# Order of the vector engine's work in a round of the gated update of a graph network

### Which function is being tuned?

```python
for i in range(NUM_STEPS):                      # 3 steps
    m = h @ W[i]
    msg = edge_weight[:, None] * m[src]
    agg = jax.ops.segment_sum(msg, dst, num_segments=n_nodes)
    h = _gru_cell(agg, h, w_ih, w_hh, b_ih, b_hh)

def _gru_cell(m, h, w_ih, w_hh, b_ih, b_hh):
    gi = m @ w_ih.T + b_ih;  gh = h @ w_hh.T + b_hh
    gi_r, gi_z, gi_n = jnp.split(gi, 3, axis=-1);  gh_r, gh_z, gh_n = jnp.split(gh, 3, axis=-1)
    r = jax.nn.sigmoid(gi_r + gh_r)
    z = jax.nn.sigmoid(gi_z + gh_z)
    n = jnp.tanh(gi_n + r * gh_n)
    return (1.0 - z) * n + z * h

x = _layernorm(x + gru(x), axis=-1)             # the last line of the network
```

### What does the change do?

DVE's list in a round is put in another order. `gated` and `pre` of the new tile (t) move from the end of the round to the place behind `add` of the tile before it (t-1). `skip` (t-3) moves from ahead of `add` to behind `pre`; `moments` (t-3), `scale_msgs` (t+2) and `averages` (t-3) follow. No instruction is added or taken away. The line of semaphores `out_there`, which ScalarE and DVE both raised, becomes two, one for each of them (`copied_out`, `skipped`), and the waits on it name the one that the item needs.

```diff
                     diff(at(time - 1))
                     sum_msgs(at(time + 1))
                     mix(at(time - 1))
-                    skip(at(time - 3))
                     spreads(at(time - 4))
                     add(at(time - 1))
+                    gated(at(time))
+                    pre(at(time))
+                    skip(at(time - 3))
                     moments(at(time - 3))
                     scale_msgs(at(time + 2))
                     averages(at(time - 3))
-                    gated(at(time))
-                    pre(at(time))
...
+        copied_out, skipped = Line(g, "rows_copied_out", kept), Line(g, "skip_added", normed)
...
+        def out_there(item):
+
+            return skipped if item.final else copied_out
...
                     h_there.this(pe, item)
-                    out_there.back(pe, item, 2)
+                    if item.n >= 2:
+                        out_there(order[item.n - 2]).this(pe, order[item.n - 2])
...
-                    out_there.inc(nc.scalar.copy(row_buf(item), back_ps[:, item.n % 2]), item)
+                    copied_out.inc(nc.scalar.copy(row_buf(item), back_ps[:, item.n % 2]), item)
...
-                    out_there.inc(nc.vector.tensor_tensor(row_buf(item), flat(residual(item)), back_ps[:, item.n % 2],
+                    skipped.inc(nc.vector.tensor_tensor(row_buf(item), flat(residual(item)), back_ps[:, item.n % 2],
                                                           ALU.add), item)
```

More of the change, by code:

```diff
@@ L2322, in gru_pass @@
             "msgs_scaled", "a_turned", "a_summed", "i_product", "pre_there")]
-        r_prod, z_prod, n_prod, r_there, z_there, gated_there, new_there, diff_there, mixed_there, h_there, back, \
-            out_there = [Line(g, n, order) for n in (
+        r_prod, z_prod, n_prod, r_there, z_there, gated_there, new_there, diff_there, mixed_there, h_there, back = [Line(g, n, order) for n in (
                 "r_product", "z_product", "n_product", "r_there", "z_there", "gated_there", "new_there", "diff_there",
-                "mixed_there", "h_new_there", "back_there", "out_there")]
+                "mixed_there", "h_new_there", "back_there")]
+        copied_out, skipped = Line(g, "rows_copied_out", kept), Line(g, "skip_added", normed)
         stats_there, mv_there, var_there, out_scaled = [Line(g, n, normed) for n in (
@@ L2404, in load_rows @@
                             before = rows_in_items[p - IN]
-                            (out_there if before.final else h_turned).this(sp, before)
+                            (skipped if before.final else h_turned).this(sp, before)
                         rows_there.inc(sp.dma_start(flat(residual(item)), rows_of(g.x3, item)), item)
@@ L2409, in load_rows @@
                         if before.final:
-                            out_there.this(sp, before)
+                            skipped.this(sp, before)
                         else:
@@ L2430, in keep_rows @@
                     if item is not None and not item.final:
-                        out_there.this(sp, item)
+                        copied_out.this(sp, item)
                         if not item.slot and item.t == TILES - 1:
@@ L2656, in moments @@
                         return
-                    out_there.this(v, item)
+                    skipped.this(v, item)
                     s = stats_there.at(item) % 4
@@ L2769, in gru_pass @@
                      pre_there, r_prod, z_prod, n_prod, r_there, z_there, gated_there, new_there, diff_there,
-                     mixed_there, h_there, back, out_there, stats_there, mv_there, var_there, out_scaled, rstd_there,
+                     mixed_there, h_there, back, copied_out, skipped, stats_there, mv_there, var_there, out_scaled, rstd_there,
                      shift_there):
```

### What does the profiler show before the change?

The page is one execution under the profiler, slowest core; times in us unless marked ns, Lnnn a source line. Parts: engine busy times, 40 slices in busy tenths (PEclk is TensorE's granted clock), DMA queues, the critical chain, the costliest instruction groups (busy, mean ns, idle before and its releaser), DMA issues. The chain is left out here.

```text
span 9013.8 us, 103898 instructions
## 1 busy us (share of the span) xinstructions
PE 4996.8 (55%) x19115; PEld 3416.6 (38%) x19115; DVE 4954.5 (55%) x18195; ACT 2964.6 (33%) x6054; POOL 5082.6 (56%) x5084
## 2 busy tenths in 40 slices
PE   6545551009666444444433843830089988888664
PEld 5444440006566333333433532520045544433332
DVE  3756661004577221224557337359967777878755
ACT  3022220001355101113420100148856655555422
POOL 0035554767677776776776556555566632221577
PEclk9977775555677555555555555555599999999887
DMA  7133342222588111117741231235556654454322
GB/s 212 37 120 116 116 116 89 53 54 78 135 202 197 29 22 20 22 27 194 164 112 43 70 105 44 69 122 191 187 180 204 201 172 159 158 158 140 116 74 63
DMA packets 773325, 1030.43 MB, mean 114 GB/s; under 512 B 214814, under 2 KB 417523, under 8 KB 772294
## 3 DMA queue, kind: packets, MB, share of 16 engines
q1 hardware_dynamic: 549558, 766.04, 26.9%
q0 software_dynamic: 138560, 158.70, 9.8%
q10 hardware_dynamic: 84944, 103.00, 3.6%
HBM read 567.39 MB, written 472.53 MB: 115 GB/s over the span
## 5 line engine op out<-in xcount | busy, mean ns | idle before, releaser
L1012 PE MATMUL pass_sum_ps<-pass_sums,pass_carry 1*128 1x129 f32 (+2 forms) x1960 | 739.8, 479 | 47.7 <-ACT pass_sums L1028 47.7
L999 PE MATMUL pass_sum_ps<-pass_scaled,pass_same 128*128 128x136 f32 (+1 forms) x784 | 278.4, 474 | 870.9 <-DVE pass_carry L983 697.8
L1028 ACT COPY pass_sums<-pass_sum_ps 128x129 f32<-128x129 f32 (+2 forms) x980 | 241.4, 246 | 1561.6 <-PE pass_sum_ps L1012 1535.7
L999 PE MATMUL pass_sum_ps<-pass_rowbuf,pass_same 128*128 128x129 f32 (+1 forms) x1176 | 420.2, 475 | 430.0 <-DMA pass_rowbuf<-hid_a,pass_stage_gather 286.4
L2487 PE MATMUL pass_gate_ps<-pass_node_h,w_hid 128*128 128x512 f32 x1176 | 613.6, 648 | 42.2 <-ACT pass_new L2520 42.2
L481 PE MATMUL pass_look_ps<-pass_hist_sb,pass_oh_t 98*125 98x256 f32 x1600 | 444.9, 427 | 342.3 <-DVE pass_junk_lo L525 341.9
L1298 ACT ACTIVATE pass_x_sb<-pass_y,pass_ln_shift,pass_ln_rstd 128x128 f32<-128x128 f32 x1176 | 482.5, 480 | 443.6 <-POOL pass_ln_shift L1290 437.7
L2708 POOL DMA_INDIRECT pass_msgs<-h,slot_ref x392 | 406.6, 1037 | 321.7 <-PE pass_turn_ps L1245 165.1
L1012 PEld LDWEIGHTS pass_sum_ps<-pass_sums,pass_carry 1*128 1x128 f32 x1960 | 487.6, 308 | 242.5 <-issue 118.8
L579 POOL DMA_INDIRECT rec_dst<-pass_rec_stage,pass_place x200 | 238.6, 1193 | 588.0 <-issue 316.0
L934 POOL DMA_INDIRECT agg_dst<-pass_sums,pass_stage_scatter x392 | 409.7, 1045 | 267.7 <-issue 138.3
(11 more groups left out here) (285 smaller groups left out, 15305.2 us busy)
## 6 DMA issues: line engine op xcount, KB each, us to landing
h<-pass_rows_out SPq DMA_DIRECT2D x294, 256.0 KB
pass_agg<-agg_dst SPq DMA_DIRECT2D x196, 272.0 KB
pass_xin<-in_x_dram SPq DMA_DIRECT2D x196, 256.0 KB
x<-pass_x_sb ACTq DMA_DIRECT2D x196, 256.0 KB
pass_xin<-x SPq DMA_DIRECT2D x196, 256.0 KB
pass_rows_in<-x SPq DMA_DIRECT2D x196, 256.0 KB
h_turned<-pass_node_new SPq DMA_DIRECT2D x196, 256.0 KB
pass_node_h<-h_turned SPq DMA_DIRECT2D x196, 256.0 KB
```

The costliest lines, as they stand in the source:

```text
L999: nc.tensor.matmul(sum_ps[:, u, 0:wide], same[:, half, u, :], scaled[:, half, u, 0:wide], start=True, stop=False)
L1012: ins = nc.tensor.matmul(sum_ps[:, u, 0:wide], carry[0:1, half, u, :], prev, start=False, stop=True)
L1028: ins = nc.scalar.copy(sums[:, half, u, 0:wide], sum_ps[:, u, 0:wide])
```

### What were the times without the change?

| what | value |
|---|---|
| median of 3 runs | 9015.04 us (9014.32 to 9031.69) |
| the profiled execution, its own time | 9015.5 us |
| its span | 9013.8 us |
| PE / DVE / ACT / POOL busy in the whole span | 55% / 55% / 33% / 56% |

### What was expected?

Bound differs by stage: TensorE full in step 0, no engine full in step 1, GpSimd setting the pace late in step 2. Terms +29 - 15 - 12 + 17 = +19 us gave 9034 us, range 9000 to 9070 us.

### What happened to the run time?

Slower: a run takes 0.61% more time than it did.

The changed kernel takes 9080.93 us (median of 4 runs, 9072.94 to 9083.35). The kernel before took 9023.37 us in the runs beside it (9014.32 to 9035.26). The ratio is 1.0061, with a 95% interval of 1.0045 to 1.0077: slower by 0.6%, and beyond the forecast range.

A forecast was written before the change was run, and what follows sets the result against it.

The forecast's parts named there:

- Step 0: TensorE full; its turn of the messages starts about 0.6 us later in 49 slot tiles, +29 us.
- Step 1: Two final tiles per five-round group regain tanh wait, later turn takes about as much; 45 groups at -0.3 us, -15 us.
- Lone node rounds: Step 2's 18 lone node rounds have no weights to wait for; 0.7 us gained each, -12 us.
- First slot rounds: Step 2 slot rounds: turn starts later, behind pre, skip, moments and weights; +1.1 us for some 15 rounds, +17 us.
- The term of 1.1 us: Step 2 slot rounds: turn starts near 8463.2 instead of 8462.13, +1.1 us a round.
- The rest of step 2: Late in step 2 GpSimd sets the pace; the slot-round loss was counted only until then, with no later term.
- The strongest way to the other side: Step 1's groups win the whole tanh wait of both final tiles, 1.6 us each: 72 us, time near 8977 us.

### Why was the prediction wrong in size, though right in direction?

**The main cause.** The change made the kernel 0.6% slower (9080.93 us against 9023.37 us) because it put the message weights behind the new tile's gate in DVE's list, and TensorE's turn of the messages, which stands ahead of all its next products, waits for the weights. With the weights alone put back ahead of the gate, and all else as changed, the kernel took 8975.38 us, 0.53% less than the kernel before (ratio 0.9947). With the old order and the weights alone moved last it took 9062.26 us (1.0037). The split of the semaphores alone gave 9026.50 us (0.9999).

**How far off.** The forecast was 9034 us, +19 us on 9015.04 us. In the runs beside the changed kernel the kernel before took 9023.37 us, so 8.3 us of the 46.9 us by which the forecast was off are the base, and the other 38.6 us are the change: +57.6 us measured, three times what was forecast. Most of that lies in two steps, the gain of step 1 (19 us) and the last rounds of step 2 (13 us).

**Step 0: right.** The forecast said that TensorE is full there, and that the later turn costs 49 slot tiles 0.6 us each, 29 us. From the first slot tile of step 0 to its 49th it became 30.3 us longer (641.85 to 672.19 us), and the turn's wait for the weights rose by 30.4 us (15.4 to 45.8 us). The edges of the step added 2.9 us.

**Step 1: the step that failed most.** The forecast had 45 groups of five rounds, each with two tiles of the last step, at -0.3 us, written as -15 us (it is -13.5): DVE's wait for ScalarE's tanh, filled by work that now stands behind the early gate, less about as much for the late turn. Measured is +4.1 us. The sign of the two effects was right, but the late turn ate all of the gain. DVE's wait for tanh fell from 164.5 to 86.2 us, and a new wait of 58.4 us rose at the gate, for products that start after the turn. With the weights ahead of the gate that wait was 9.9 us, and step 1 took 43.8 us less than before (1006.39 against 1050.20 us). So with the weights out of the way the early gate is worth about 1 us a group, and the late turn costs a little more than that (47.9 us, from 1006.39 to 1054.27 us); the mis-sized term is the balance of the two, +0.1 us a group where the forecast left -0.3. With the weights between `pre` and skip, also behind the gate, step 1 took 1048.71 us, with 56.3 us at the gate. In the old order the late weights alone cost nothing in step 1 (1048.06 us): the two moves are not to be added up. With the gate in its old place DVE waited only 10.8 us there for products.

**Lone node rounds: right in kind, too large.** In the 18 rounds of node tiles alone the forecast gave 0.7 us each, 12 us; measured are -6.9 us. Most of these rounds did become 0.76 us shorter (5.45 to 4.69 us). But the one long round, in which ScalarE stands for over 20 us waiting for GpSimd's norm factors, grew by 2.0 us (24.56 to 26.57 us), as it did in each kernel with the early gate. And the last of these rounds carry weights for the slot tiles that come next, which the forecast had left out: the last two took 16.8 us together instead of 14.5 us. With the weights ahead of the gate or between `pre` and skip these two took 13.5 and 13.6 us, and the stage gave 10 us (111.04 and 111.18 us against 121.16 us).

**First slot rounds: right sum from wrong terms, by luck.** The forecast had the slot rounds of step 2 lose 1.1 us each for 15 rounds, +17 us; the first 16 rounds gave +18.2 us. But the first eight lost 2.7 us each (7.69 to 10.36 us), and the next eight gave 3.2 us back: in the kernel before GpSimd already set the pace there, with three rounds of 15.5 us, and in the changed kernel all eight took about 10.2 us. The term of 1.1 us counted products at full clock. TensorE's idle time ahead of each turn grew from 1.44 to 2.44 us, 1.0 us as forecast. Behind it two pairs of products took 1.92 and 1.65 us instead of 1.02 us, TensorE needed 7.50 us instead of 5.81 us from the turn to the end of the last product, and the granted clock over these rounds fell from 1.00 to 0.83, that is, part of each round at 1.2 GHz instead of 2.4. That is 1.7 us a round that the forecast had put at nothing. With the weights moved ahead of skip and moments the idle time was 0.94 us, the clock 1.00 and the round 7.19 us: 3.17 us less for 1.5 us less of idle time. The Trainium skill ("TensorE: Matmul & The Clock Gate", section on HAM oscillation) tells of a loop in which a wait ahead of each block lets the clock fall, so that every block starts cold; the trace agrees in kind, with 0.83 against 1.00 and the slow products at the head of each round.

**The rest of step 2: not seen.** The forecast let GpSimd's pace hold the last 32 slot rounds as they were. They took 13.3 us more (353.59 to 366.86 us), though GpSimd did the same work. Its last 250 gathers and placings took 266.2 us instead of 256.8 us. From the start of the first to the start of the last it was 374.2 us instead of 364.3 us, as much longer as the last 32 rounds and the end behind them together (+13.3 and -3.4 us). Of these 250, 40 took over 1.25 us (mean 1.45 us), against 15 before (mean 1.47 us); most others took 1.0 us. What sets the long ones apart is what DVE was doing when they started. All 40, and all 15 before, started while DVE was at an instruction with two inputs from SBUF (difference, mixing product, sum, weights) that had 0.4 us or more still to run. In all six kernels profiled, 145 of the 146 transfers that started so were long, and the remaining run time of the DVE instruction appears in the transfer's: about 1.07 us with 0.2 to 0.25 us left, 1.19 us with 0.3 to 0.35, 1.48 us with 0.6 to 0.7. Where none of the four was running at the start, no transfer took over 1.05 us, not even beside other DVE instructions (gates, running sum, skip, moments) with 0.4 us or more to run. The new order makes more transfers start under the mixing product and the weights. The Trainium skill ("GPSIMD Engine Reference", section 8, Key points) says that GpSimd shares its SBUF interfaces with DVE and contends with DVE instructions that have two SBUF inputs; the trace agrees, with 1.45 us against 1.0 us. That this contention is the cause is read from the traces; no run was made to take it away.

**The strongest way to the other side.** The forecast named step 1 winning the whole wait for tanh, 72 us and 8977 us. In the changed order it did not come. With the weights ahead of the gate 43.8 us of it came, and that kernel stood at 8975 us, with gains in the lone node rounds and the first slot rounds as well and no loss in step 0: near to 8977 us, but from other terms.

### What carries over to other kernels?

When an engine's list is put in another order to fill a wait, look for the instruction in the list that lets another engine start, and move that one first, or leave it where it was: here the place of one instruction of 0.68 us per slot tile decided between 0.5% faster and 0.6% slower. Check for each stage apart whether the released engine is full, as then every bit of lateness is paid, and whether the new order closes a loop between two engines within one round. A sum of durations over such a loop is too low if the idle time that it opens drops TensorE's clock.

### What did the runs show of the hardware?

- With TensorE idle for 2.44 us ahead of each turn, in rounds of 10.4 us, the granted clock over eight rounds was 0.83, and the first products of the round shown took 1.92 and 1.65 us instead of 1.02 us. With 0.94 or 1.44 us, in rounds of 7.2 to 7.7 us, the clock was 1.00.
- An engine that sets the pace can be slowed by the order of another: GpSimd's indirect transfers took 1.45 us instead of 1.0 us where they started while DVE had 0.4 us or more left of an instruction with two SBUF inputs. Over the six kernels profiled, 15, 15, 22, 25, 28 and 40 long ones among the last 250 stood with 364.3, 364.3, 369.1, 370.2, 373.0 and 374.2 us from the first start to the last.
